# An attention and deformable-convolution kernel on one core: max products paired on 64 rows, score banks from two to three, loops written out, stacks stored by slot

## The diff under test

The max products use 64 rows, four of the six products of parts, in place of 96. The first 512 keys of a tile are multiplied from rows 0 to 63 of the stacks, the others from copies (twins) on rows 64 to 127; the copies lie in the buffers of the convolution's image and weights, and a group's copies are loaded by two more DMAs. `MAX_PACE` now counts tiles of 1024 keys, two per four scores, which are as many products as before. Scores have three banks (0, 1, 7), and the value sums one (6) for both halves of a group. The loops over groups on TensorE, VectorE, ScalarE and the sync engine are written out. The split into parts reads PSUM directly on ScalarE and VectorE, and a weight copy on GpSimd orders the channels so that each slot of a stack is stored as 64 rows, six stores per stack, and a stack comes back in one load instead of six. The stacks of the second image, and the constants and weights for the convolutions, move to GpSimd's queue, behind the first maxima; the deformable weights are loaded when the last max product is done. The offset's bias and grid are split into bf16 parts.

```diff
-MAX_PACE = (4, 4, 4, 4, 4, 4, 4, 4)
+MAX_PACE = (2, 2, 2, 2, 2, 2, 2, 2)
...
+SCORE_BANKS = (0, 1, 7)
+O_BANK = 6
...
-        q_parts = nc.dram_tensor("q_parts", (BATCH, 3, CH, PIX), BF16).ap()
-        k_parts = nc.dram_tensor("k_parts", (BATCH, 3, CH, PIX), BF16).ap()
+        q_rows = nc.dram_tensor("q_rows", (GROUPS, len(A_PARTS), CH // 2, PIX), BF16).ap()
+        k_rows = nc.dram_tensor("k_rows", (GROUPS, len(A_PARTS), CH // 2, PIX), BF16).ap()
+        qk_bias = nc.dram_tensor("qk_bias", (CH, 2), F32).ap()
...
+        w_rows = acc0[:, CH:3 * CH]
+        q_twin = (flat[:, :, :].rearrange("p b n -> p (b n)").bitcast(BF16),
+                  cur[:, :, :, :].rearrange("p b h w -> p (b h w)").bitcast(BF16))
+        k_twin = [wdc_sb[:, :, :].rearrange("p l n -> p (l n)").bitcast(BF16)[:, n * GROUP * HALF:(n + 1) * GROUP * HALF]
+                  for n in range(2)]
...
-        def split(engine, b, op, spare):
-
-            u, made, rest_made = 2 * b + op, split_done[b][op], rest_done[b][op]
-            engine.wait_ge(whole_ready, 2 * u + 2)
-            engine.tensor_copy(parts[:, u, 0, :], whole[:, u, :]).then_inc(made, 1)
-            engine.wait_ge(made, 1)
-            engine.tensor_sub(left[:, spare, :], whole[:, u, :], parts[:, u, 0, :]).then_inc(rest_made, 1)
-            engine.wait_ge(rest_made, 1)
-            engine.tensor_copy(parts[:, u, 1, :], left[:, spare, :]).then_inc(made, 1)
-            engine.wait_ge(made, 2)
-            engine.tensor_sub(parts[:, u, 2, :], left[:, spare, :], parts[:, u, 1, :]).then_inc(made, 1)
-            engine.wait_ge(made, 3)
-
-        def stack_up(engine, b, op):
-
-            stack, dram, order = ((q_stack, q_parts, A_PARTS), (k_stack, k_parts, B_PARTS))[op]
-
-            def store(s):
-                engine.wait_ge(split_done[b][op], s + 1)
-                engine.dma_start(dram[b, s], parts[:, 2 * b + op, s, :]).then_inc(parts_out[b][op][s], STEP)
-
-            def load(g, s):
-                engine.wait_ge(parts_out[b][op][s], STEP)
-                h0 = g % 2 * GROUP
-                for slot in range(len(order)):
-                    if order[slot] == s:
-                        dst = stack[HD * slot:HD * (slot + 1), g * GROUP * PIX:(g + 1) * GROUP * PIX]
-                        engine.dma_start(dst.rearrange("d (h n) -> d h n", h=GROUP),
-                                         dram[b, s].rearrange("(h d) n -> d h n", h=HEADS)[:, h0:h0 + GROUP, :]
-                                         ).then_inc(stacks_in[op][g], STEP)
-
-            store(0)
-            store(1)
-            load(2 * b, 0)
-            store(2)
-            load(2 * b, 1)
-            load(2 * b, 2)
-            for s in range(3):
-                load(2 * b + 1, s)
+        def low_part(engine, b, op):
+
+            u = 2 * b + op
+            engine.wait_ge(mid_ready, u + 1)
+            engine.tensor_sub(parts[:, u, 2, :], left[b][:, op, :], parts[:, u, 1, :]).then_inc(low_ready[op], 1)
+
+        def store_rows(engine, g, op, part):
+
+            b = g // 2
+            u = 2 * b + op
+            if part == 0:
+                engine.wait_ge(high_ready, 2 * u + 2)
+            elif part == 1:
+                engine.wait_ge(mid_ready, u + 1)
+            else:
+                engine.wait_ge(low_ready[op], b + 1)
+            half = g % 2 * (CH // 2)
+            for slot, s in enumerate((A_PARTS, B_PARTS)[op]):
+                if s == part:
+                    engine.dma_start((q_rows, k_rows)[op][g, slot], parts[half:half + CH // 2, u, part, :]
+                                     ).then_inc(rows_out[op][g], STEP)
+
+        def load_stack(engine, g, op):
+
+            engine.wait_ge(rows_out[op][g], len(A_PARTS) * STEP)
+            engine.dma_start((q_stack, k_stack)[op][0:STACK, g * GROUP * PIX:(g + 1) * GROUP * PIX],
+                             (q_rows, k_rows)[op][g].rearrange("s (d h) n -> (s d) (h n)", h=GROUP)
+                             ).then_inc(stacks_in[op][g], STEP)
+
+        def stack_up(engine, g, op):
+
+            for part in range(3):
+                store_rows(engine, g, op, part)
+            load_stack(engine, g, op)
+
+        def load_twins(engine, g):
+
+            for op in range(2):
+                engine.wait_ge(rows_out[op][g], len(A_PARTS) * STEP)
+            engine.dma_start(q_twin[g % 2][64:128, 0:GROUP * PIX], q_rows[g, 0:4].rearrange("s (d h) n -> (s d) (h n)", h=GROUP)
+                             ).then_inc(twins_in[g], STEP)
+            engine.dma_start(k_twin[g % 2][64:128, :].rearrange("p (h n) -> p h n", h=GROUP),
+                             k_rows[g, 0:4].rearrange("s (d h) n -> (s d) h n", h=GROUP)[:, :, HALF:PIX]
+                             ).then_inc(twins_in[g], STEP)
 
         def wait_stacks(engine, g):
             for op in range(2):
-                engine.wait_ge(stacks_in[op][g], len(A_PARTS) * STEP)
+                engine.wait_ge(stacks_in[op][g], STEP)
...
-            sp.dma_start(cst_sb[:, :], cst).then_inc(cst_in, STEP)
-            sp.dma_start(prm_sb[:, :], prm).then_inc(prm_in, STEP)
+            sp.dma_start(gmat, cst[:, 0:128]).then_inc(gmat_in, STEP)
+            sp.dma_start(prm_sb[:, 256:640], prm[:, 256:640]).then_inc(wv_in, STEP)
+            sp.wait_ge(bias_out, 2 * STEP)
+            sp.dma_start(qkb_sb[:, :], qk_bias).then_inc(bias_in, STEP)
             sp.wait_ge(consts_set, 4)
             sp.dma_start(k_stack[MAXROW:MAXROW + 2, :].rearrange("s (h n) -> s h n", n=PIX),
                          ones2[:, :].unsqueeze(1).to_broadcast([2, GROUPS * GROUP, PIX])).then_inc(ones_in, STEP)
             stack_up(sp, 0, 0)
+            load_twins(sp, 0)
+            stack_up(sp, 1, 0)
+            load_twins(sp, 1)
...
-            step_rows(0, 0)
-            for g in range(1, GROUPS):
-                wait_stacks(sp, g)
-            with sp.Fori(0, GROUPS - 1) as g:
-                step_rows(g, 1)
-                step_rows(g + 1, 0)
-            step_rows(GROUPS - 1, 1)
+            for s in range(2 * GROUPS):
+                if s == 2:
+                    wait_stacks(sp, 2)
+                if s == 3:
+                    wait_stacks(sp, 3)
+                step_rows(s // 2, s % 2)
+                if s in (1, 3):
+                    sp.wait_ge(max_scores, (s + 1) * MAXT)
+                    load_twins(sp, s // 2 + 2)
+            sp.wait_ge(max_scores, 2 * GROUPS * MAXT)
+            wdc_slots = wdc_sb[:, :, :].rearrange("p l (k n) -> p l k n", k=TAPS)
+            wdc_taps = w_dc.rearrange("p l (k n) -> p l k n", k=TAPS)
+            sp.dma_start(wdc_slots[:, :, 1:TAPS, :], wdc_taps[:, :, 0:TAPS - 1, :]).then_inc(wdc_in, STEP)
+            sp.dma_start(wdc_slots[:, :, 0:1, :], wdc_taps[:, :, TAPS - 1:TAPS, :]).then_inc(wdc_in, STEP)
...
+            pool.wait_ge(prm_in, 2 * STEP)
+            for op in range(2):
+                cols = slice(op * CH, (op + 1) * CH)
+                nc.gpsimd.tensor_copy(w_rows[:, cols].rearrange("p (g d h) -> p g d h", g=2, d=HD),
+                                      wqk[:, cols].rearrange("p (g h d) -> p g d h", g=2, h=GROUP)).then_inc(w_ready, 1)
+            low_part(nc.gpsimd, 0, 0)
+            low_part(nc.gpsimd, 1, 0)
+            low_part(nc.gpsimd, 1, 1)
...
-                    stack_up(pool, 1, 0)
-                    nc.gpsimd.memset(cur[:, :, :, :], 0.0).then_inc(border_set, 1)
+                    pool.wait_ge(max_in, STEP)
+                    for late in (2, 3):
+                        for op in range(2):
+                            stack_up(pool, late, op)
+                    pool.dma_start(cst_sb[:, 128:], cst[:, 128:]).then_inc(cst_in, STEP)
+                    pool.dma_start(woff_sb[:, :, :, :], w_off).then_inc(conv_in, STEP)
+                    for part in range(3):
+                        pool.dma_start(cbias_sb[3 * part:3 * part + 3, :], c_bias).then_inc(grid_in, STEP)
+                        pool.dma_start(grid_sb[3 * part:3 * part + 3, :], grid).then_inc(grid_in, STEP)
+                    pool.dma_start(coef_sb[:, :].bitcast(U16), coef).then_inc(coef_in, STEP)
...
-            act.wait_ge(x_in, BATCH * STEP)
-            wdc_slots = wdc_sb[:, :, :].rearrange("p l (k n) -> p l k n", k=TAPS)
-            wdc_taps = w_dc.rearrange("p l (k n) -> p l k n", k=TAPS)
-            act.dma_start(wdc_slots[:, :, 1:TAPS, :], wdc_taps[:, :, 0:TAPS - 1, :]).then_inc(conv_in, STEP)
-            act.dma_start(wdc_slots[:, :, 0:1, :], wdc_taps[:, :, TAPS - 1:TAPS, :]).then_inc(conv_in, STEP)
-            act.dma_start(woff_sb[:, :, :, :], w_off).then_inc(conv_in, STEP)
-            act.dma_start(cbias_sb[:, :], c_bias).then_inc(conv_in, STEP)
-            act.dma_start(grid_sb[:, :], grid).then_inc(conv_in, STEP)
-            act.dma_start(coef_sb[:, :].bitcast(U16), coef).then_inc(coef_in, STEP)
+            act.dma_start(prm_sb[:, 0:256], prm[:, 0:256]).then_inc(prm_in, STEP)
```

(166 more changed lines are left out.)

20 lines of the change are left out of this document (8 added, 12 removed).

## The program it belongs to

```python
def _L0_conv_ref(x, norm_gamma, norm_beta, qkv_w, qkv_b, proj_w, proj_b):   # x: (2, 128, 32, 32), 8 heads of 16
    h = _group_norm(x, norm_gamma, norm_beta)
    qkv = jnp.einsum('oc,bchw->bohw', qkv_w, h) + qkv_b[None, :, None, None]
    q, k, v = jnp.split(qkv, 3, axis=1)
    q, k, v = (heads(q), heads(k), heads(v))
    scale = hd ** (-0.5)
    attn = jax.nn.softmax(jnp.einsum('bhnd,bhmd->bhnm', q, k) * scale, axis=-1)
    out = jnp.einsum('bhnm,bhmd->bhnd', attn, v)
    ...
    out = jnp.einsum('oc,bchw->bohw', proj_w, out) + proj_b[None, :, None, None]
    return x + out

def _L1_conv_ref(x, ...):
    residual = x
    dy1, dx1 = build_offset(conv2d(x, w_tm1, b_tm1), conv2d(x, w_tr1, b_tr1))
    out = deform_conv(x, dy1, dx1, w_dc1)
    out = jax.nn.relu(group_norm(out, g1, be1, GROUPS))
    dy2, dx2 = build_offset(conv2d(out, w_tm2, b_tm2), conv2d(out, w_tr2, b_tr2))
    out = deform_conv(out, dy2, dx2, w_dc2)
    out = group_norm(out, g2, be2, GROUPS)
    return jax.nn.relu(out + residual)

x = _L0_conv_ref(x, ...)
x = _L1_conv_ref(x, ...)
```

## The kernel as it stood

| | |
|---|---|
| median of 3 runs | 532.43 us (529.42 to 533.49) |
| the profiled execution's own time | 533.47 us |
| its span | 531.7 us |
| granted TensorE clock, mean | 0.927 |

### Its profile

One profiled execution on the slowest core, in us unless ns is written; L12 is line 12 of the kernel. 1 busy time (PEld: TensorE's weight loads), 2 busy tenths in 40 slices (PEclk: granted clock), 3 DMA queues, 4 the chain that ended last, 5 costly groups with the idle time before them and its releaser, 6 DMA issues.

```text
span 531.7 us, 8838 instructions
## 1 busy us (share of the span) xinstructions
PE 449.0 (84%) x3046; PEld 189.7 (36%) x3046; DVE 347.3 (65%) x480; ACT 235.5 (44%) x455; POOL 48.9 (9%) x82
## 2 busy tenths in 40 slices
PE   0734838999999999999889776998999899988991
PEld 0320102222222222222122223555655565556771
DVE  6654955887788787886133666466857674767743
ACT  1400005666767766776733264128133812281211
POOL 4094400000000000021001022000010001000000
PEclk9985557999999999999999995999999989999996
DMA  8299970000000000000000000000000000000101
GB/s 289 73 182 190 179 96 1 2 1 2 0 1 0 1 0 1 0 1 2 1 1 0 2 0 1 1 2 1 1 1 2 1 1 1 1 2 2 41 1 44
DMA packets 8481, 15.04 MB, mean 28 GB/s; under 512 B 2763, under 2 KB 3083, under 8 KB 8446
## 3 DMA queue, kind: packets, MB, share of 16 engines
q10 hardware_dynamic: 3772, 7.32, 7.0%
q1 hardware_dynamic: 3762, 4.81, 3.8%
q0 software_dynamic: 912, 2.43, 2.5%
HBM read 10.23 MB, written 4.26 MB: 27 GB/s over the span
## 4 chain that ended last, share of the span: by engine, by line
PE 74%; DVE 10%; ACT 6%; DMA 6%; issue 3%; ACTq 0%; SPq 0%; DVEq 0%
PE ps L1253 14%; PE ps L1076 13%; PE ps L1087 11%; PE ps L1176 11%; PE ps L1068 9%; PE ps L1161 4%; DVE mx L724 4%; DMA k_parts<-arena 3%; ACT arena L598 2%; DMA max_rows<-mxT 2%; PE ps L1049 2%; PE ps L1184 2%; ACT arena L572 2%; PE ps L1142 2%; PE ps L1193 1%
## 5 line engine op out<-in xcount | busy, mean ns | idle before, releaser
L724 DVE TENSOR_REDUCE mx<-ps 128x1 f32<-128x1024 f32 x128 | 152.8, 1222 | 49.7 <-PE ps L1068 48.5
L572 ACT ACTIVATE arena<-ps 128x512 f32<-128x512 f32 x256 | 139.1, 595 | 82.8 <-PE ps L1076 80.8
L1068 PE MATMUL ps<-arena 96*128 (+1 forms) x256 | 104.6, 427 | 14.4 <-DMA arena<-k_parts 10.7
L1076 PE MATMUL ps<-arena 98*128 (+1 forms) x256 | 98.5, 392 | 19.7 <-DMA arena<-max_rows 9.0
L1253 PE MATMUL ps<-arena 128*128 128x140 f32 (+9 forms) x576 | 80.6, 295 | 6.7 <-DVE arena L909 6.7
L588 ACT COPY arena<-ps 128x512 f32<-128x512 f32 x32 | 18.7, 585 | 127.6 <-PE ps L1176 127.6
L1253 PEld LDWEIGHTS ps<-arena 128*128 128x128 f32 x576 | 69.9, 196 | 13.8 <-DVE arena L909 8.1
L1076 PEld LDWEIGHTS ps<-arena 98*128 (+1 forms) x256 | 24.1, 97 | 123.2 <-ACT arena L572 59.7
L1087 PE MATMUL ps<-arena 128*32 128x512 f32 x512 | 67.4, 604 | 0.0
L1176 PE MATMUL ps<-wdc_sb,flat 128*32 128x256 f32 x1024 | 64.2, 392 | 0.0
L1176 PEld LDWEIGHTS ps<-wdc_sb,flat 128*32 128x32 f32 x1024 | 30.7, 112 | 27.7 <-issue 11.0
(11 more groups left out here) (121 smaller groups left out, 303.0 us busy)
## 6 DMA issues: line engine op xcount, KB each, us to landing
arena<-k_parts ACTq DMA_DIRECT2D x24, 128.0 KB, 8.9
arena<-q_parts SPq DMA_DIRECT2D x12, 128.0 KB, 4.6
k_parts<-arena ACTq DMA_DIRECT2D x6, 256.0 KB, 7.8
arena<-q_parts POOLq DMA_DIRECT2D x12, 128.0 KB, 9.8
wdc_sb<-in_w_dc ACTq DMA_DIRECT2D x1, 1024.0 KB
q_parts<-arena SPq DMA_DIRECT2D x3, 256.0 KB, 2.1
q_parts<-arena POOLq DMA_DIRECT2D x3, 256.0 KB, 4.5
coef_sb<-in_coef ACTq DMA_DIRECT2D x1, 578.2 KB, 7.3
```

The costliest lines, as they stand in the source:

```text
L572: nc.scalar.activation(probs[:, u % PBUF, :], ps[:, u % 2, :], ACT.Exp, scale=float(HD) ** -0.5).then_inc(probs_ready, 1)
L724: nc.vector.reduce_max(mx[:, i:i + 1], ps[:, buf:buf + 2, :], AX.XY).then_inc(max_taken, 1)
L1068: last = nc.tensor.matmul(ps[:, 2 + 2 * (i % 2) + keys, :], q_stack[0:STACK, head_cols(g, j, qt * 128, 128)], k_stack[0:STACK, head_cols(g ...
L1076: nc.tensor.matmul(ps[:, u % 2, :], k_stack[0:STACK + 2, head_cols(g, j, kt * 128, 128)], q_stack[0:STACK + 2, head_cols(g, j, half * HALF ...
```

## Measured

Faster: a run takes 5.0% less time than it did.

The median fell from 531.14 to 504.69 us (503.46 to 506.13), a ratio of 0.950 with an interval of 0.945 to 0.955. The forecast was 494 us, with 479 to 511 as its range. First the page of the changed kernel: the head, TensorE's granted clock, and the groups that answer to the earlier trace rows.

What follows compares the result with a forecast made beforehand. The prediction took TensorE to set the attention's pace before the change and VectorE to end last after it. It summed 532.4 - 20 (six full steps) - 8 (steps 6 and 7) - 10 (start) = 494 us, between 479 and 511.

Steps and rivals of the forecast that it cites:

- This wait, and that a third bank ends it: Attention quarter: two score banks leave ScalarE idle during the value products (period 3.2 us); a third lets it work through them.
- That a full step would take 22 us: Attention steps: a full step put at 22 us in place of 25.25; six full steps save 20 us.
- VectorE end last: Full step: two maxima of 1.222 us per quarter, copies and negations make VectorE last; TensorE needs about 2.3 us.
- a small cost: Full step: emptying the single value bank before the next half's sums costs VectorE and TensorE a little.
- That steps 0 and 1 would be like the others: First attention steps: counted among the six full steps at 22 us each, with no extra wait.
- its other ending: Slower, chance 0.04: pairs run serially; first group's traffic and GpSimd's late loads delay start and steps 1 to 3, 540 us.
- That steps 6 and 7 would gain 8 us: Last attention steps, taken as without maxima: the quarter falls from 2.88 us to 2.3, about 8 us saved.
- That the start would gain 8 to 10 us: Ahead of the steps: freer queues and a shorter maxima trip through DRAM save 8 to 10 us.
- the prediction put 4 us in place of 10.9: Start-up: the maxima's 10.94 us trip to DRAM should fall to about 4.
- The first max product was expected where it was: Start-up: the first max product, after the load that lands at 45.7, stays about where it is.
- the convolutions, counted as unchanged: Convolutions: no change in time, so no term in the sum.

## Afterwards

### Why the prediction held in its range, and where its terms missed

**The main cause.** The third score bank made the kernel faster. With it alone taken back the kernel took 528.2 us, against 504.7 with it and 531.1 before the change. ScalarE needs 2.06 us for the four exponentials of a quarter (four scores, two max tiles, four value products); with two banks it stands idle for 1.04 us of a quarter, about as long as the value products hold TensorE (1.0 us), and TensorE then waits for ScalarE in turn. The quarter is 3.21 us with two banks and 2.72 with three. This wait, and that a third bank ends it, is what the prediction said. The paired max products were worth only 6 us: with them made one after the other on 96 rows the kernel took 510.7 us. With both taken back it took 533.7 us, so all the rest of the change together gave nothing: its earlier start was spent again in the steps. There the max products now come as whole tiles behind two scores, where one product stood behind each score, and with two banks a quarter takes 3.32 us in that order against 3.10 before the change. So some 10 us of the third bank's 23 (an estimate: six steps of eight quarters at 0.22 us) only make good what that order costs; the order was not changed by itself.

**That a full step would take 22 us: near the number, by luck, on a wrong bound.** It took 22.4 (44.75 for two; 25.25 before). The prediction had VectorE end last, with TensorE at 2.3 us a quarter. In fact TensorE needs 2.72 and sets the pace: in two steps it is without work for only 1.05 us, and VectorE is busy for 39.77 of 44.75. That 1.05 us is one wait for VectorE to copy out the single value bank, which the prediction had named as a small cost. The step that failed is the price of the pair: two 0.22 us products were taken off, and the turns (changes between kinds of product) that the 64-row pair brings in were not priced. TensorE loses 0.108 us at each change between 98-row scores, 64-row pairs and 32-column value products, five in a quarter. Four scores take 4 x 0.216 us, two pairs 2 x 0.216, the value products 0.86 (a second group of them right behind the first adds 0.85 us) and the turns 5 x 0.108: 2.70 us. Before there were two turns, around the value products, since 96-row and 98-row products follow each other for nothing. In a kernel with the same instructions and one turn fewer in a quarter, pairs that stood back to back were 0.22 us apart, while a score behind a pair came 0.32 us later: it is the turn that costs. The Trainium skill, TensorEngine Tiling (Array Packing), section Tiling Modes, says that a change of the tiling mode, unlike one of the tile, drains TensorE; this trace agrees, with 0.108 us for each such change.

**That steps 0 and 1 would be like the others: wrong.** They took 53.2 us in place of 44, and 51.3 before. GpSimd's transfers of the second image ran while the second step's maxima went through DRAM; that took 10 us (83.5 to 93.7), and TensorE stood 3.3 us. Behind that idle time TensorE ran mostly at half clock (granted 0.59 from 94.4 to 98.0 us), and the first quarter took 4.27 us in place of 2.72; the start of step 0 had half clock as before (granted 0.50 from 65.8 to 72.6 us, and from 81.1 to 85.5 before). The prediction named these transfers as a danger in its other ending, and put nothing for them in the sum. With the last group's transfers held back, and what follows them in GpSimd's queue, the wait was gone in the trace and the two steps took 49.7 us; a wait of 1.5 us came ahead of step 2 in its place, and the median of the timed runs, 504.9 us, did not fall.

**That steps 6 and 7 would gain 8 us: 3.2.** A quarter without max products takes 2.40 us (2.3 expected; 2.88 before), but TensorE stands 3.9 us ahead of the last step until the deformable weights are in, and then loses about 1.4 us at a granted clock of 0.54 (the next two quarters took 3.68 and 2.50 us). Without this wait the gain would be about 8.5 us (an estimate: 3.2 and these 5.3), 1.3 of them from shorter products of the offset's bias in the last step (the stretch that holds them fell from 7.31 to 6.01 us), which were not counted. The loads of the weights can only begin when the last max product has read its twins, since they share the buffer. That product began at 219.98 us, yet the loads were issued at 226.4, as they stand behind the maxima's last trip in the sync engine's program. The diff shows this, and the prediction left it out; no run moved these loads. The prediction also took both steps as free of maxima, while in the trace of before, as in its own row at 240.36 us, the first half of step 6 still holds the max products of step 7.

**That the start would gain 8 to 10 us: too little, 15.3.** The trip of the first maxima through DRAM, with the load back, fell from 14.4 us (66.5 to 80.85) to about 5. Its first half, the stores, for which the prediction put 4 us in place of 10.9, landed 1.5 us after their issue. The first max product was expected where it was and came 4.7 us earlier (41.2 for 45.9); no run shows why. That the second image's transfers are out of the trip's way explains part of its fall: with these begun at once, it took 9 us and the first score came 4.3 us later. The other 5 us of the fall, to 9 from 14.4, are not explained by any run: before the change seven loads of 128 KB into the key stacks were issued beside the trip (10.7 us to landing), where now a stack comes in one load, but whether that is the reason was not tried. With the transfers begun at once, however, the second step no longer waited and step 1 ended at the same time (118.9 against 119.0 us), so that part of the earlier start was only borrowed.

**The sum.** The start gave 5 us more than counted, the steps 15 us less (12.8 of 28), and the convolutions, counted as unchanged, 2 us (232.3 against 234.3). These 2 us may be the offset's bias too: one of its products took 0.97 us before and takes 0.31, and six of the eight stand there; it was not tried alone. That carries 494 to 502, near the profiled execution's 501.6 us of span; the median of all runs is 504.7. So the forecast missed by 11 us and not by more partly by luck: the start and the convolutions gave back half of what the steps lacked.

### What to carry to other kernels

Before a product is made narrower, list the kinds of product in the order in which TensorE takes them: a turn that costs half a product eats most of what a pair saves, unless products of one kind stand together. How many may stand together was set here by the PSUM banks between TensorE and ScalarE, which empties them; a third bank was worth four times the pairing, and grouping four scores on three banks lost 20 us. A transfer that is moved out of one wait should be followed to the next wait that it can meet.

### What the hardware showed that was not expected

A change between forms of product costs 0.108 us at full clock, half of the 0.216 us that a 512-column product of either form takes, and a change between 96 and 98 rows nothing. Two 64-row products on the two halves of the rows cost as much together, 0.22 us behind a pair of their own kind, as one 96-row product does. After 3.31 us without work TensorE's granted clock was 0.59 from 94.4 to 98.0 us, most of that at the lower level of 1.2 GHz, and 1.00 behind it, so that the wait cost 4.9 us in all. After 3.92 us without work ahead of the last step it was 0.54 from 232.47 to 237.77 us; after 1.52 us without work, in the run with the last group's transfers held back, it stayed at 1.00 (116.98 to 122.0 us).

A store of 2 KB to DRAM landed 1.4 to 1.5 us after its issue where the DMA engines were nearly idle (the first maxima's stores, 60.7 to 62.1 us), and 10.8 to 10.9 us after it before the change, beside the second image's stack loads (DMA share 0.84 from 66.5 to 79 us, against 0.04 in the first case).
